# Mamba mixer and expert layer on one core: small vector operands in PSUM, some functions on ScalarE, decay sums spread by transfers

**Trace summary.** How to read it: one execution, slowest core, us unless ns; L and a number is a source line. 1 busy time by engine, 2 the same in 40 slices (tenths; PEclk the granted TensorE clock), 3 DMA queues, 4 the chain that set the end, 5 groups by cost and what they waited for, 6 DMA issues and landing times. The chain is left out here.

```text
span 1403.2 us, 27454 instructions
## 1 busy us (share of the span) xinstructions
PE 1229.4 (88%) x8580; PEld 1072.8 (76%) x8580; DVE 1033.4 (74%) x3121; ACT 863.0 (62%) x1885; POOL 919.8 (66%) x1087
## 2 busy tenths in 40 slices
PE   2899999999999999999999999749989898998960
PEld 2678778777877877877777787549989898888950
DVE  3788998998999999899899989644434434443894
ACT  2677777777777677777777777524434434444553
POOL 0567777667766766766776676626667666673586
PEclk9899999999999999999999999859999999999985
DMA  4700011001101100100110100135676676664565
GB/s 155 246 1 31 28 31 50 26 27 44 34 26 37 41 26 30 49 26 26 45 34 26 33 32 20 38 110 152 166 176 169 159 181 156 163 163 101 183 204 171
DMA packets 113926, 119.90 MB, mean 85 GB/s; under 512 B 20880, under 2 KB 100048, under 8 KB 113872
## 3 DMA queue, kind: packets, MB, share of 16 engines
q1 hardware_dynamic: 99536, 96.16, 21.7%
q0 software_dynamic: 14336, 23.08, 8.7%
HBM read 70.63 MB, written 48.56 MB: 85 GB/s over the span
## 5 line engine op out<-in xcount | busy, mean ns | idle before, releaser
L1055 POOL TENSOR_TENSOR mamba_arena<-mamba_arena 128x512 f32<-128x512 f32 (+2 forms) x384 | 383.2, 1009 | 239.1 <-DVE mamba_arena L832 193.8
L476 PE MATMUL bank<-identity,mamba_arena 128*128 128x128 f32 x704 | 112.4, 279 | 53.3 <-DVE mamba_arena L941 27.7
L832 DVE TENSOR_TENSOR mamba_arena<-bank,mamba_arena 128x512 f32<-128x512 f32 (+1 forms) x224 | 136.4, 610 | 18.7 <-PE bank L520 10.0
L476 PEld LDWEIGHTS bank<-identity,mamba_arena 128*128 128x128 f32 x704 | 84.8, 146 | 80.1 <-issue 27.3
L1407 PE MATMUL bank<-xt_hi,wsgu_hi 128*128 128x256 f32 x384 | 113.9, 297 | 6.1 <-DVE xt_lo L1781 2.7
L1407 PE MATMUL bank<-xt_lo,wsgu_hi 128*128 128x256 f32 x384 | 109.3, 285 | 0.0
L1407 PE MATMUL bank<-xt_hi,wsgu_lo 128*128 128x256 f32 x384 | 109.2, 284 | 0.0
L685 ACT ACTIVATE mamba_arena<-bank 128x512 f32<-128x512 f32 x192 | 100.4, 540 | 9.0 <-PE bank L476 6.4
L832 DVE TENSOR_TENSOR mamba_arena<-bank_s,mamba_arena 128x1024 f32<-128x1024 f32 x64 | 77.9, 1217 | 3.5 <-ACT bank_s L725 2.2
L1407 PEld LDWEIGHTS bank<-xt_hi,wsgu_hi 128*128 128x128 f32 x384 | 73.7, 192 | 7.6 <-DVE xt_lo L1781 3.3
L689 ACT ACTIVATE mamba_arena<-x_all,mamba_arena 128x256 f32 (+1 forms) x128 | 69.5, 594 | 13.0 <-DVE mamba_arena L878 7.8
(11 more groups left out here) (376 smaller groups left out, 4494.2 us busy)
## 6 DMA issues: line engine op xcount, KB each, us to landing
experts_arena<-in_egu SPq DMA_DIRECT2D x64, 256.0 KB, 3.5
routed_sum<-zeros SPq DMA_DIRECT2D x1, 8320.0 KB, 29.1
x_all<-in_x SPq DMA_DIRECT2D x32, 256.0 KB, 2.7
token_table<-mamba_arena SPq DMA_DIRECT2D x64, 128.0 KB, 1.7
normed_transposed<-mamba_arena SPq DMA_DIRECT2D x32, 256.0 KB, 2.1
experts_arena<-normed_transposed SPq DMA_DIRECT2D x32, 256.0 KB, 3.6
experts_arena<-in_edown SPq DMA_DIRECT2D x64, 128.0 KB, 2.9
experts_arena<-routed_sum SPq DMA_DIRECT2D x32, 256.0 KB, 3.5
```

Of the source, the lines that this page charges most:

```text
L476: return nc.tensor.transpose(out, in_, identity[:, :])
L832: return nc.vector.tensor_tensor(out, a, b, op)
L1055: return nc.gpsimd.tensor_tensor(out, a, b, op)
```

**Timings so far.**

- median of 3 runs: 1409.17 us (1408.44 to 1410.65)
- profiled execution, span: 1403.2 us
- PE busy, whole span: 1229.4 us, 88%
- DVE busy: 1033.4 us, 74%
- ACT busy: 863.0 us, 62%
- POOL busy: 919.8 us, 66%
- 400 to 600 us: PE, DVE, ACT, POOL busy: 190.90, 182.00, 146.95, 141.22 us of 200
- 860 to 1400 us: PE, DVE, ACT, POOL busy: 439.38, 276.90, 242.89, 344.35 us of 540
- transfer of 128 KB into `token_table`, issue to landing: 1.7 us, median

**Reference program.**

```python
zxbcdt = einsum('bld,ed->ble', X, W_in)
z, xBC, dt = split(zxbcdt)              # 512, 768, 8 columns
xBC = silu(causal_conv(xBC, 4 taps) + conv_b)
x, Bm, Cm = split(xBC)
dt = softplus(dt + dt_bias);  A = -exp(A_log);  dA = exp(dt * A)
h = h * dA + (dt * x) Bm                # per head, token by token
y = h Cm + D * x
y = rmsnorm(y * silu(z)) * norm_w
x = x + layernorm(y @ W_out.T)          # then router, 8 of 64 experts, shared expert
```

**Patch.**

- The 128x2 and 128x16 operations of VectorE get one operand or their result in PSUM: free columns of bank 2 for the negated means and for the router's `rest`, of bank 1 for parts of the dt chain. Bank 1 gives up columns for it, so ZA falls from 248 to 216; the three z products go from 256, 264, 264 columns to 224, 296, 296. Five small operations are added (three negated means, a second copy of dt and of the high part of a).
- The negated absolute value and u + 1 leave VectorE; ScalarE does Abs, Exp with scale -1 and Copy with bias 1.
- The causal mask's bf16 matmuls are gone. Rows of `run_fixed` and `run_moving` that held zeros now hold pair indicators and -32768. They mask whole pairs of tokens, and a GpSimd operation on 128x256 multiplies C·B by the triangle for the rest. The bound of one step falls from 128 to 88.
- GpSimd's 64x1024 product that spread the sums to heads is replaced by 16 transfers per step, of 4 rows x 128 values each, issued on SP's queue.
- `xdt` of sequence 1 reads its x from bank 2. Setup builds the new rows.

```diff
-ZA = DI // 2 - NH
+ZA = DI // 2 - 5 * NH
-BOUND, GRID, BURIED = 128.0, 12288.0, 32768.0
+BOUND, GRID, BURIED = 88.0, 12288.0, 32768.0
...
+        z_first = bank[1][:, 0:NB * (ZA + NH)].rearrange("p (b f) -> p b f", b=NB)
+        grown_p, den_p, soft_p, dt_p = (bank[1][:, NB * (ZA + NH) + n * NB * NH:NB * (ZA + NH) + (n + 1) * NB * NH].rearrange("p (b h) -> p b h", b=NB)
+                                        for n in range(4))
+        rest_p = bank[2][:, 272:272 + NB * NE].rearrange("p (b e) -> p b e", b=NB)
+        minus_x, minus_o, minus_2 = (bank[2][:, 400 + n * NB:400 + (n + 1) * NB] for n in range(3))
...
+                    if real(j0):
+                        eng.wait_ge(run_kept, j0 + 1)
+                        for b, seg_done in enumerate((seg_done0, seg_done1)):
+                            if real(j0 - 1):
+                                eng.wait_ge(seg_done, j0)
+                            for h in range(NH):
+                                rows = slice(32 * b + 4 * h, 32 * b + 4 * h + 4)
+                                eng.dma_start(plain(run_moving[rows, b, h, :]), plain(run_t[rows, :])).then_inc((run_spread0, run_spread1)[b], 16)
...
-                        eng.wait_ge(run_spread, j0 + 1)
+                        eng.wait_ge(run_spread0, 128 * j0 + 128)
                         for q in range(2):
-                            nc.tensor.matmul(bank_s[:, q, :], run_fixed[:, 0, :], run_moving[:, 4 * q:4 * q + 4, :].rearrange("p h t -> p (h t)"),
-                                             start=True, stop=False)
-                            last = nc.tensor.matmul(bank_s[:, q, :], identity_bf[:, :], later_bf[:, :].unsqueeze(1).broadcast_to([P, 4, P]),
-                                                    start=False, stop=True)
+                            last = nc.tensor.matmul(bank_s[:, q, :], run_fixed[:, 0, :], run_moving[:, 0, 4 * q:4 * q + 4, :].rearrange("p h t -> p (h t)"),
+                                                    start=True, stop=True)
...
-                        nc.scalar.activation(sp["u"], sp["nabs"], ACT.Exp).then_inc(dt_exp, 1)
+                        nc.scalar.activation(sp["abs"], sp["x"], ACT.Abs).then_inc(dt_abs, 1)
+                        nc.scalar.activation(sp["u"], sp["abs"], ACT.Exp, scale=-1.0).then_inc(dt_exp, 1)
+                        nc.scalar.activation(sp["w"], sp["u"], ACT.Copy, bias=1.0).then_inc(dt_more, 1)
...
-                        nc.vector.scalar_tensor_tensor(shift_2, mv_2[:, :, 0], -1.0, rs_2, ALU.mult, ALU.mult).then_inc(x2_shift, 1)
+                        nc.vector.tensor_scalar(minus_2, mv_2[:, :, 0], -1.0, None, ALU.mult).then_inc(x2_minus, 1)
+                        tt(shift_2, minus_2, rs_2, ALU.mult).then_inc(x2_shift, 1)
-                        nc.vector.scalar_tensor_tensor(sp["nabs"], sp["x"], -1.0, sp["x"], ALU.mult, ALU.min).then_inc(dt_nabs, 1)
-                        nc.vector.tensor_scalar(sp["w"], sp["u"], 1.0, None, ALU.add).then_inc(dt_more, 1)
-                        nc.vector.tensor_scalar(sp["d"], sp["w"], -1.0, None, ALU.add).then_inc(dt_grown, 1)
+                        nc.vector.tensor_scalar(grown_p, sp["w"], -1.0, None, ALU.add).then_inc(dt_grown, 1)
-                        nc.vector.scalar_tensor_tensor(sp["num"], sp["d"], 0.0, sp["ln"], ALU.is_equal, ALU.add)
-                        nc.vector.scalar_tensor_tensor(sp["den"], sp["d"], 0.0, sp["d"], ALU.is_equal, ALU.add).then_inc(dt_ratio, 1)
+                        nc.vector.scalar_tensor_tensor(den_p, sp["w"], 1.0, grown_p, ALU.is_equal, ALU.add).then_inc(dt_ratio, 1)
+                        nc.vector.scalar_tensor_tensor(soft_p, grown_p, 0.0, sp["ln"], ALU.is_equal, ALU.add).then_inc(dt_ratio, 1)
...
-                        nc.vector.scalar_tensor_tensor(sp["dt"], sp["x"], 0.0, sp["sp"], ALU.max, ALU.add).then_inc(dt_ready, 1)
+                        nc.vector.scalar_tensor_tensor(dt_p, sp["x"], 0.0, soft_p, ALU.max, ALU.add).then_inc(dt_ready, 1)
+                        nc.vector.scalar_tensor_tensor(sp["dt"], sp["x"], 0.0, soft_p, ALU.max, ALU.add).then_inc(dt_kept, 1)
...
-                        tt(run_moving[0:HALF, :, :], run_t[0:HALF, :].unsqueeze(1).broadcast_to([HALF, NH, P]),
-                           head_of[0:HALF, :].unsqueeze(2).broadcast_to([HALF, NH, P]), ALU.mult).then_inc(run_spread, 1)
...
+                    if real(j0):
+                        eng.wait_ge(cb_ready, j0 + 1)
+                        tt(cb, cb, upto[:, :].unsqueeze(1).broadcast_to([P, NB, P]), ALU.mult).then_inc(cb_masked, 1)
```

More of the change, by code:

```diff
@@ L175, in build @@
         shift_x, shift_2 = view(NB), view(NB)
-        sp = {k: view(NB, NH) for k in ("x", "nabs", "u", "w", "d", "ln", "num", "den", "q", "inv", "sp", "dt", "a", "a_grid")}
+        sp = {k: view(NB, NH) for k in ("x", "abs", "u", "w", "ln", "inv", "dt", "a")}
         logit = view(NB, NE + 1)
@@ L180, in build @@
         expd = view(NB, NE)
-        rest = view(NB, NE)
         picked = view(NB, NE)
@@ L207, in build @@
         wsdown_raw = x_all[:, 0, STEPS // 2 + KD * 2 * FS // DM:STEPS // 2 + KD * 2 * FS // DM + FS // P, :]
+        pair_of = arena[0][:, setup_start + KD * E_IN:setup_start + KD * E_IN + P]
+        pair_own, pair_past = (arena[0][:, setup_start + KD * E_IN + n * P:setup_start + KD * E_IN + (n + 1) * P] for n in (1, 2))
+        row_pair = arena[0][:, setup_start + KD * E_IN + 3 * P:setup_start + KD * E_IN + 3 * P + 1]
+        row_heads = arena[0][:, setup_start + KD * E_IN + 3 * P + 1:setup_start + KD * E_IN + 3 * P + 33].rearrange("p (m h) -> p m h", h=NH)
+        MASK_ROWS = ((0, 1, 0), (32, 0, 32), (64, 1, 32), (96, 0, 64))
         w_in_raw = arena[0][:, setup_start:setup_start + KD * E_IN].rearrange("p (k e) -> p k e", k=KD)
@@ L220, in build @@
         s_head = sem("s_head")
+        s_iota, s_rows, s_pairs, s_heads = sem("s_iota"), sem("s_rows"), sem("s_pairs"), sem("s_heads")
         with nc.Block() as block:
@@ L236, in _ @@
                                         fill=0.0, base=0, pattern=[[-1, P]], channel_multiplier=1).then_inc(s_sel, 1)
+                nc.gpsimd.iota(pair_of, pattern=[[1, HALF], [0, 2]], base=0, channel_multiplier=0,
+                               allow_small_or_imprecise_dtypes=True).then_inc(s_iota, 1)
+                nc.gpsimd.iota(row_pair, pattern=[[1, 1]], base=0, channel_multiplier=1,
+                               allow_small_or_imprecise_dtypes=True).then_inc(s_iota, 1)
             @block.vector
@@ L246, in _ @@
                 nc.vector.tensor_copy(upto_bf[:, :], upto[:, :])
[L247 to L250, removed]
+                nc.vector.tensor_reduce(row_heads, identity[:, :].rearrange("p (m h j) -> p m h j", h=NH, j=4), AX.X, ALU.add).then_inc(s_heads, 1)
@@ L251, in _ @@
+                dve.wait_ge(s_heads, 1)
+                nc.vector.tensor_reduce(head_of[:, :], row_heads.rearrange("p m h -> p h m"), AX.X, ALU.add).then_inc(s_head, 1)
                 nc.vector.memset(plain(run_fixed[:, :, :]), 0.0).then_inc(s_head, 1)
-                dve.wait_ge(s_head, 2)
+                dve.wait_ge(s_iota, 2)
+                for first, b, back in MASK_ROWS:
+                    rows = slice(first, first + 32)
+                    nc.vector.tensor_scalar(row_pair[rows], row_pair[rows], -float(back), None, ALU.add).then_inc(s_rows, 1)
@@ new lines, in _ @@
+                dve.wait_ge(s_rows, 4)
+                nc.vector.tensor_scalar(pair_own, pair_of, row_pair, None, ALU.is_equal).then_inc(s_pairs, 1)
+                nc.vector.tensor_scalar(pair_past, pair_of, row_pair, -BURIED, ALU.is_lt, ALU.mult).then_inc(s_pairs, 1)
+                dve.wait_ge(s_head, 2)
+                dve.wait_ge(s_pairs, 2)
+                for first, b, back in MASK_ROWS:
+                    rows = slice(first, first + 32)
+                    nc.vector.tensor_copy(run_fixed[rows, b, :], pair_own[rows])
+                    if first < HALF:
+                        nc.vector.memset(plain(run_moving[rows, 1 - b]), 0.0)
+                    nc.vector.tensor_copy(run_moving[rows, b], pair_past[rows].unsqueeze(1).broadcast_to([32, NH, P]))
@@ L253, in _ @@
                 for b in range(NB):
                     nc.vector.tensor_copy(run_fixed[32 * b:32 * b + 32, b, :], ones[32 * b:32 * b + 32, :])
-                nc.vector.tensor_scalar(run_moving[HALF:P, :, :], head_of[HALF:P, :].unsqueeze(2).broadcast_to([HALF, NH, P]),
-                                        -1.0, None, ALU.mult)
+                for b in range(NB):
+                    rows = slice(HALF + 32 * b, HALF + 32 * b + 32)
+                    nc.vector.tensor_scalar(run_moving[rows, b], head_of[rows, :].unsqueeze(2).broadcast_to([32, NH, P]), -1.0, None, ALU.mult)
@@ L304, in build @@
         x_shift = sem("x_shift")
+        x_minus, o_minus, x2_minus = sem("x_minus"), sem("o_minus"), sem("x2_minus")
         x_normed = sem("x_normed")
@@ L310, in build @@
         dt_raw = sem("dt_raw")
```

(68 more changed lines are left out.)

51 lines of the change are left out of this document (23 added, 28 removed).

**After the run.** Change in run time: -0.94%.

The kernel after takes 1392.89 us (median, 1392.44 to 1394.92), the kernel before 1408.81 us in the same comparison: a ratio of 0.9906, 95% interval 0.9878 to 0.9934. That is faster by about 1%: 16 us by the medians and 13 by the ratio, where 40 were forecast. The profiled execution spans 1391.2 us.

A forecast was written before the change was run, and what follows sets the result against it. VectorE was taken to bound the loop, with TensorE nearly as full; about 1.4 us less on VectorE became net 1.3 us per step, times 32 is 42 us, less 2 us of setup: 1369 us, range 1342 to 1400.

The forecast's parts named there:

- VectorE's small operations: VectorE in the loop: slow tiny operations removed or shortened, about 1.4 us per iteration left after added operations and waits.
- The transfers: Sums to TensorE: eight issues at 0.43 us plus 1.7 us landing need 5.1 us, so TensorE waits 0.4 us.
- The start: Setup ahead of the loop: costs 2 us, taken off the 42 us gain.
- The mask: TensorE: two mask matmuls per sequence go, 0.39 us each, about 0.5 us per sequence, mostly making room.
- The strongest way to the other side: Small transfers: 0.6 us each, 2.5 us landing; TensorE waits 2.5 us per step, about 1412 us; slower 0.10.

The follow-up runs named there:

- the fastest version: Kernel after the change, with the 16 transfers replaced by two GpSimd products of 32 x 1024, one per sequence: 1328.72 us, ratio 0.9431.

**Why the prediction was wrong.**

**The main cause.** The change is worth 79 us without its transfers, and they give 64 us of it back. With the spread put back on GpSimd and all else of the change kept, the kernel took 1328.7 us, against 1392.9 with the transfers and 1407.8 before. About 18 us of this is a single wait at the start. The rest is 1.46 us in every iteration.

**The step that failed** is the price of the transfers: a wait of 0.4 us per iteration, paid for by TensorE's saved matmuls, and nothing at the start. Per iteration the parts measured 1.44 us gained by the vector part, 0.92 gained by the mask part and 1.46 lost by the transfers, 0.90 net, where 1.3 were forecast. Over the loop that is about 12 us of the miss of 24 (1369 forecast, 1392.9 measured). The start is the other part: about 17 us, less the 2 us of setup that the forecast had counted and a slightly shorter end.

**VectorE's small operations, forecast as 1.4 us per iteration: right in cause, the size in part by luck.** Operations of 0.17 us took 0.5 to 0.8 because they waited for GpSimd's operation beside them. With the vector part alone (small operands in PSUM, two functions on ScalarE) the iteration fell from 27.02 to 25.58 us and the kernel took 1360.5 us. That the place of the operands matters, and not the number of operations alone, is shown by moving only the eight small tiles to SBUF in the fastest version: from 1328.7 to 1396.0 us, with operations that end within 0.03 us of GpSimd's. About 14 us of these 67 are a lower clock in some iterations. How the 47 us of the vector part divide between the operands and the two functions was not measured in the kernel before; in the fastest version, putting the functions back alone cost 63 us, some 23 of them by the clock.

The 1.4 us were added up from VectorE's operations, but VectorE's busy time fell by 2.0 us per iteration. What limited the gain was TensorE. The forecast read that it waits 2.6 us per iteration; the trace before has it busy 25.72 of 27.02 us, 1.3 idle, and with the vector part alone it is busy all the time. From there on a wait of TensorE, or work taken off it, counts in full.

By the Trainium skill (SBUF — State Buffer, section "Who interferes with whom"), a VectorE instruction with two SBUF inputs contends with a GpSimd instruction that reads SBUF, one in a two-port mode (both of its ways into SBUF used at once), which `tensor_scalar` can enter, contends with GpSimd, and one with at most one SBUF input outside those modes does not. The trace agrees: a product on 128x2 took 648 ns with both inputs in SBUF and 149 with one in PSUM, and `tensor_scalar` took 772 ns from SBUF to SBUF and 167 ns once its output lay in PSUM.

**The transfers, forecast as a wait of 0.4 us that the missing mask matmuls pay for: wrong in size and in what it was set against.** The forecast took 0.43 us per issue, the price of a store of 128 rows. A transfer of 4 rows takes 0.63 us on the queue. The trace before had a nearer neighbour, which was not read: two stores of 64 rows into `count_table` took 1.18 us. Eight issues are 5.0 us, landing 1.2, so the sums came 6.2 us after they were ready, not 5.1, and TensorE waited 1.2 us. Waiting for sixteen transfers instead of eight made the wait 6.16 us, so issues in line are what it consists of. The wait also came at a time when TensorE had none to hide it in, so it took all of what the mask matmuls had freed, and more: an iteration takes 25.58 us with the vector part alone, 24.66 with the mask part added, and 26.12 with the transfers as well.

The Trainium skill says (DMA: Bandwidth & Descriptors, section "Issuing engines are not separate DMA queues") that the time to initiate a DMA is usually small beside the DMA itself. For these transfers of 2 KB the trace has it otherwise: 0.63 us on the queue for each, beside 1.2 us from the end of the last issue to the matmul, and with eight in line ahead of one consumer it is 5.0 of 6.2 us.

**The start, forecast as 2 us of setup: a term was missing.** In the profiled execution the first step begins 1.4 us later than before, but it does not in any other kernel with the same longer setup, so this is not shown to be the setup's. The first step's transfers had to queue behind the 8 MB zero fill, issued just ahead of the loop on the same queue. TensorE stood still for 15.72 us, and its granted clock was 0.50 in the first 4 us behind that and 0.70 on average over 8. The fill was in the trace before as well, 23.6 us on this queue; nothing that TensorE soon needed stood behind it then. With the zero fill issued later the kernel took 1374.2 us instead of 1392.9.

**The mask, forecast as 0.5 us per sequence for TensorE and as mere room for the transfers: right in size.** Behind the vector part it is worth 0.92 us per iteration (25.58 to 24.66), with the spread split in two GpSimd products, which it needs. In the kernel before, alone, it made the time 1412.6 us where 1405.3 stood beside it, and the trace shows why: iterations at full clock took 26.66 or 27.02 us instead of 27.02, and every second or third 28.2 at a mean clock of 0.94. What brings the clock down there is open.

**The strongest way to the other side,** slow small transfers that eat the gain, was the right mechanism. The issue price it named (0.6 us) was the real one; the landing was 1.2 us and not 2.5, and the queue at the start was not in it.

The sum from first to last step: 31 iterations of 0.90 us less give 27.9 us, the start takes about 17 back, 11 remain (837.3 to 826.2 us). The later first step takes 1.4 and the time behind the last step is 2.4 shorter, which makes the 12 us between the two profiled spans (1403.2 and 1391.2).

**What to carry to other kernels.**

Where VectorE and GpSimd are both busy, look for tiny VectorE operations of 0.5 to 1 us that end with a GpSimd operation: one operand in PSUM, or ScalarE, frees them, and only then do savings on TensorE show. Before a product is replaced by transfers, price them by a transfer of like shape on the same queue, multiply by how many stand in line ahead of the consumer, and look at what else is on that queue at the first step. Move one part at a time: here one part was worth 47 us, one was worth nothing until the first was in, and one cost 64 us. And add up what the next engine in line has to give: here TensorE's 1.3 us of idle time, not VectorE's sum, set the first gain.

**What the runs showed that was not expected.**

- A transfer's time on SP's queue went with its shape and not with its bytes: for transfers in line 0.63 us each with 4 rows of 512 bytes, 0.61 with 8 such rows (4.89 us for eight), 0.59 to 0.64 with 64 rows, but 0.44 with 128 rows of 256 bytes to 1 KB, and 0.34 for a single store of 128 rows of 2 KB. Why is open; no run separates row count from the rest.
- GpSimd's product took 1.89 us for 64 rows x 1024 and 1.89 us for 32 rows x 1024, so splitting it in two doubled it.
- TensorE's granted clock fell behind some of its waits, and the matmuls after them ran at the lower of its two levels, 1.2 GHz: 1058 ns instead of 591. It fell in every iteration behind waits of 6.2 us, and in some iterations of kernels that wait 1.3 us in one place (functions back), 1.2 and 0.4 in two (SBUF operands), or 0.4 to 0.9 in three (mask alone). In the kernel before, with 0.9 and 0.4 us, and in the kernel after, with 1.2, it stayed at 1.00 in the middle of the loop. By subtraction (what is left beyond 31 times the growth of an undisturbed iteration, or of the wait) this cost about 14 us with SBUF operands and the spread on GpSimd, 5 with SBUF operands and the transfers, 23 with the functions back, and 86 with sixteen transfers awaited. What decides between the iterations is open.
- The matmuls of z in bank 1, narrowed from 256 to 224 columns, kept their pace: 275 ns against 280.
